# Output bias on VectorE instead of TensorE, and a frequency stage in eight half-column units

## The diff under test

The frequency stage works in 8 units: a unit is one half of the columns (128 of each half of the rows) of a batch. Every product has 256 columns in place of 512, `spec_out` has 4 copies of 512 elements per unit (both parities at once), `conv_out` 4 of 256, and `spectral_product` its 16 instructions with half the elements each. Since the two units of a batch lie in different halves of the buffers, `spec_out` of a unit waits only for the unit but one before, and so does the fold. TensorE runs three forward units ahead. SyncE still moves whole batches.

In the attention output the bias products, the identity copy and the two parts of the bias are gone. VectorE adds the gated bias to the reloaded rows in `x_again` (`add_bias`), ahead of `residual`, which adds them to PSUM as before.

```diff
+UNITS = 2 * B
+COLS = D // 2
...
-        bo_gated = region(T0 + 2048, B * D).rearrange("p (b n) -> p b n", b=B)
-        bo_parts = [arena_r[:, start:start + B * D].rearrange("p (b n) -> p b n", b=B) for start in (T0 + 3072, T0 + 1024)]
-        ident_r = arena_r[:, WQ0 + 1024:WQ0 + 1024 + P]
-
+        bo_gated = region(T0 + 3072, B * D).rearrange("p (b n) -> p b n", b=B)
...
-        def spectral_product(dve, link, b):
+        def spectral_product(dve, link, unit):
...
-            dve.wait_ge(spec_ready, JT * b + JT + 4)
-            join_parities(spec, parity_spec, real)
-            link(join_parities(spec, parity_spec, imag))
+            e = columns(unit)
+            dve.wait_ge(spec_ready, JP * unit + JP + 4)
+            join_parities(spec, parity_spec, real, e)
+            link(join_parities(spec, parity_spec, imag, e))
...
-            s_re, s_im, t0, t1 = spec[:, real], spec[:, imag], tmp[0], tmp[1]
+            shape = [P, JR, 2, COLS]
+            k_re, k_im = (kk_view[:, part, :, e].to_broadcast(shape) for part in (real, imag))
+            s_re, s_im, t0, t1 = spec[:, real, :, e], spec[:, imag, :, e], tmp[0][:, :, :, e], tmp[1][:, :, :, e]
...
-                if b >= 1 and parity == 0:
-                    dve.wait_ge(conv_psum, CT * (b - 1) + CT // 2)
+                if unit >= 2 and parity == 0:
+                    dve.wait_ge(conv_psum, CT * (unit - 2) + CT // 2)
...
-                    sp.wait_ge(conv_ready, CT * b + CT + (parity + 1) * CT // 2)
+                    sp.wait_ge(conv_ready, 2 * CT * b + 2 * CT + (parity + 1) * CT // 2)
...
-            def spec_out(b):
-                for j in range(JT):
-                    act.wait_ge(spec_psum, JT * b + j + 1)
-                    if j == 0:
-                        act.wait_ge(parity_used, b + 1)
-                    copy(parity_spec[:, j].rearrange("p h e -> p (h e)"), ps[:, j % 4]).then_inc(spec_ready, 1)
+            def spec_out(unit):
+                if unit >= 2:
+                    act.wait_ge(parity_used, unit - 1)
+                for j in range(JP):
+                    act.wait_ge(spec_psum, JP * unit + j + 1)
+                    copy(parity_spec[:, 2 * j:2 * j + 2, :, columns(unit)],
+                         ps[:, j].rearrange("p (o h e) -> p o h e", o=2, h=2)).then_inc(spec_ready, 1)
...
-                    copy(k_stage[:, c::CT], ps[:, 4 + c].rearrange("p (h e) -> p h e", h=2)).then_inc(conv_ready, 1)
+                    copy(k_stage[:, c::CT, columns(unit)],
+                         ps[:, 4 + c, 0:D].rearrange("p (h e) -> p h e", h=2)).then_inc(conv_ready, 1)
...
-            act.wait_ge(toep_low, HEADS)
-            copy(ident_r, ident[:]).then_inc(ident_ready, 1)
-            act.wait_ge(bo_ready, 1)
-            copy(bo_parts[0], bo_gated).then_inc(bo_high, 1)
...
-            dve.wait_ge(head_summed, 4 * HEADS)
-            dve.wait_ge(bo_high, 1)
-            tt(bo_parts[1], bo_gated, bo_parts[0].bitcast(F32), ALU.subtract).then_inc(bo_low, 1)
+            def add_bias(b):
+                dve.wait_ge(bo_ready, 1)
+                dve.wait_ge(x_again_in[b % 2], 16 * (b // 2 + 1))
+                tt(x_again[b % 2], x_again[b % 2], bo_gated[:, b:b + 1, :].to_broadcast(ALL), ALU.add).then_inc(x_ready, 1)
...
-                dve.wait_ge(x_again_in[b % 2], 16 * (b // 2 + 1))
+                dve.wait_ge(x_ready, b + 1)
...
+            add_bias(0)
+            add_bias(1)
             residual(0)
             residual(1)
             for b in range(B):
                 if b == B - 1:
                     choose_experts(b - 1)
+                if b + 2 < B:
+                    add_bias(b + 2)
                 centre_logits(b)
...
-            forward(0)
-            forward(1)
-            forward(2, range(JT // 2))
-            inverse(0)
-            forward(2, range(JT // 2, JT))
-            forward(3)
-            for b in range(1, B):
-                inverse(b)
+            for unit in range(3):
+                forward(unit)
+            for unit in range(UNITS):
+                inverse(unit)
+                if unit + 3 < UNITS:
+                    forward(unit + 3)
...
-                if b == 0:
-                    pe.wait_ge(ident_ready, 1)
-                    pe.wait_ge(bo_low, 1)
-                for a in range(4):
-                    for i, part in enumerate(bo_parts):
-                        mm(ps[:, 4 + a].rearrange("p (t d) -> p t d", t=2), ident_r,
-                           part[:, b:b + 1, :].to_broadcast([P, 2, D]), start=i == 0, stop=False)
                 for tb in range(TB):
                     for cc in range(DC):
                         last = mm(ps[:, 4 + tb // 2, (tb % 2) * D:(tb % 2 + 1) * D], yT[:, cc, tb * P:(tb + 1) * P],
-                                  wo_gated[:, b, cc, :], start=False, stop=tb % 2 == 1 and cc == DC - 1)
+                                  wo_gated[:, b, cc, :], start=cc == 0, stop=cc == DC - 1)
```

More of the change, by code:

```diff
@@ L352, in adaln_block, with columns, join_parities @@
         real, imag = slice(0, JR), slice(JR, JT)
-        def join_parities(dst, src, part):
-            even, odd = (parity_tiles(src[:, part], o) for o in range(2))
+        def columns(unit):
+            return slice(unit % 2 * COLS, unit % 2 * COLS + COLS)
+        def join_parities(dst, src, part, e):
+            even, odd = (parity_tiles(src[:, part, :, e], o) for o in range(2))
             mid = part.start + JR // 2
-            nc.vector.tensor_tensor(dst[:, part.start:mid], even, odd, ALU.add)
-            return nc.vector.tensor_tensor(dst[:, mid:part.stop], even, odd, ALU.subtract)
@@ L361, in folded @@
-        def folded(b, parity):
-            return (folded_odd_0, folded_odd_1)[b % 2] if parity else folded_even
-        def spectral_product(dve, link, b):
+            nc.vector.tensor_tensor(dst[:, part.start:mid, :, e], even, odd, ALU.add)
+            return nc.vector.tensor_tensor(dst[:, mid:part.stop, :, e], even, odd, ALU.subtract)
+        def folded(unit, parity):
+            return ((folded_odd_0, folded_odd_1)[unit // 2 % 2] if parity else folded_even)[:, :, :, columns(unit)]
+        def spectral_product(dve, link, unit):
@@ L859, in _ @@
             dve.sem_inc(spec_ready, 4)
-            dve.sem_inc(parity_used, 1)
             dve.sem_inc(k_turned, 64)
@@ L894, in _ @@
             for part in (real, imag):
-                last = join_parities(kk_view, kk_parity_view, part)
+                last = join_parities(kk_view, kk_parity_view, part, slice(0, D))
             link(last)
-            for b in range(B):
-                spectral_product(dve, link, b)
+            for unit in range(UNITS):
+                spectral_product(dve, link, unit)
             stage_end(dve, 1)
@@ L1250, in _, with forward @@
             pe.wait_ge(idft_in, 16)
-            def forward(b, groups=range(JT)):
-                for n in groups:
-                    j, parity = n // 2, n % 2
-                    pe.wait_ge(spec_ready, JT * b + n + 1)
-                    for c in range(parity, CT, 2):
-                        halves = tile_view[:, c::CT, bass.ds(b, 1), 2 * D:3 * D].rearrange("p h o n -> p h (o n)")
-                        last = mm(ps[:, n % 4].rearrange("p (h e) -> p h e", h=2), dft[:, c, j * P:(j + 1) * P], halves,
-                                  start=c == parity, stop=c == CT - 2 + parity)
+            def forward(unit):
+                b = unit // 2
+                for j in range(JP):
+                    pe.wait_ge(spec_ready, JP * unit + j + 1)
+                    for parity in range(2):
+                        for c in range(parity, CT, 2):
+                            e = slice(2 * D + columns(unit).start, 2 * D + columns(unit).stop)
+                            halves = tile_view[:, c::CT, b, e]
+                            last = mm(ps[:, j, parity * D:(parity + 1) * D].rearrange("p (h e) -> p h e", h=2),
+                                      dft[:, c, j * P:(j + 1) * P], halves, start=c == parity, stop=c == CT - 2 + parity)
```

41 lines of the change are left out of this document (19 added, 22 removed).

## The program it belongs to

```python
h = _layernorm(x) * (1 + ca) + sa                    # x: 4 x 1024 x 256
q, k, v = einsum(h, W) + b                           # three projections, 256 channels each
shift_k = irfft(rfft(ssm_k_kernel, 2l) * rfft(k, 2l))[..., :l]
k = shift_k + ssm_k_D[:, None] * k                   # the frequency stage, per channel
kv = kq * vv                                         # products of 8 x 8 channel pairs of each of 32 heads
y = irfft(rfft(kv) * rfft(ssm_kernel)) + kv * D      # the mixing stage, as Toeplitz products
y = (q5 * y).sum(axis=1)
x = x + ga * (y @ Wo.T + bo)                         # the attention output
h = _layernorm(x) * (1 + cb) + sb
x = x + gb * moe(h)                                  # 8 experts, 2 of them per token, capacity 1280
```

## Where the time went without the edit

| | us |
|---|---|
| median of 3 runs | 1245.79 (1243.91 to 1246.58) |
| profiled execution, its own time | 1244.56 |
| its span in the trace | 1242.6 |

### Profiler output for the unedited kernel

The page is one execution under the profiler, slowest core; times in us unless marked ns, Lnnn a source line. Parts: engine busy times, 40 slices in busy tenths (PEclk is TensorE's granted clock), DMA queues, the critical chain, the costliest instruction groups (busy, mean ns, idle before and its releaser), DMA issues.

```text
span 1242.6 us, 16393 instructions
## 1 busy us (share of the span) xinstructions
PE 1133.9 (91%) x5520; PEld 934.8 (75%) x5520; DVE 804.5 (65%) x1476; ACT 417.9 (34%) x746; POOL 546.8 (44%) x404
## 2 busy tenths in 40 slices
PE   6999889679999999999996557999999999999996
PEld 4886334268888888888785446889898989898996
DVE  3664899479999999999436776544544444444443
ACT  3331121123333333332444221244434445344432
POOL 2230000077777777774000004385565656565623
PEclk9999999889999999999986556999999999999999
DMA  7200011254111111112331223553534444434322
GB/s 261 65 1 1 1 34 42 50 173 133 32 32 32 32 32 32 32 32 68 115 123 40 70 70 87 159 147 78 145 61 136 81 122 82 119 77 72 65 47 26
DMA packets 69358, 93.31 MB, mean 75 GB/s; under 512 B 5652, under 2 KB 57620, under 8 KB 69320
## 3 DMA queue, kind: packets, MB, share of 16 engines
q1 hardware_dynamic: 51304, 60.96, 15.7%
q0 software_dynamic: 18016, 31.86, 13.2%
HBM read 65.29 MB, written 23.31 MB: 71 GB/s over the span
## 4 chain that ended last, share of the span: by engine, by line
PE 80%; DVE 12%; DMA 2%; issue 2%; ACT 2%; POOL 1%; SPq 0%; DVEq 0%; POOLq 0%; ACTq 0%
PE ps L1300 27%; PE ps L1446 17%; PE ps L1462 11%; PE ps L1463 6%; DVE arena L368 5%; PE ps L1223 5%; PE ps L1335 2%; PE ps L1268 2%; PE ps L1258 2%; DVE arena L1037 1%; PE ps L1428 1%; PE ps L1356 1%; DMA qkv<-in_w 1%; PE ps L1331 1%; PE ps L1408 1%
## 5 line engine op out<-in xcount | busy, mean ns | idle before, releaser
L1446 PE MATMUL ps<-arena_rounded,w_high 128*128 128x384 f32 (+1 forms) x768 | 211.4, 356 | 2.1 <-DVE arena_rounded L796 2.1
L1300 PE MATMUL ps<-kv_high,toep_high 128*128 128x512 f32 (+1 forms) x512 | 193.9, 379 | 11.3 <-POOL kv_low L565 11.3
L565 POOL TENSOR_TENSOR kv_low<-arena,kv_high 128x512 fp32r<-128x512 f32 x128 | 187.0, 1490 | 38.8 <-ACT kv_high L617 38.8
L1300 PE MATMUL ps<-kv_low,toep_high 128*128 128x512 f32 (+1 forms) x512 | 194.0, 379 | 0.0
L1300 PE MATMUL ps<-kv_high,toep_low 128*128 128x512 f32 (+1 forms) x512 | 193.1, 377 | 0.0
L1154 DVE SCALAR_TENSOR_TENSOR hidden_low<-ps,hidden_high 128x384 fp32r<-128x384 f32 (+1 forms) x192 | 115.6, 602 | 100.1 <-ACT hidden_high L765 99.7
L589 POOL DMA_INDIRECT out<-arena x80 | 126.2, 1578 | 103.7 <-DVE arena L796 96.0
L578 POOL DMA_INDIRECT qkv<-row_scratch,arena x80 | 82.7, 1033 | 195.2 <-DVE arena L1108 169.1
L1446 PEld LDWEIGHTS ps<-arena_rounded,w_high 128*128 128x128 f32 x768 | 140.9, 190 | 13.1 <-issue 2.5
L796 DVE TENSOR_TENSOR arena<-qkv 128x512 f32 (+1 forms) x128 | 136.8, 1127 | 18.9 <-SPq L336 18.9
L765 ACT ACTIVATE hidden_high<-ps 128x384 fp32r<-128x384 f32 (+1 forms) x192 | 101.3, 528 | 126.8 <-PE ps L1446 126.8
(11 more groups left out here) (181 smaller groups left out, 1902.2 us busy)
## 6 DMA issues: line engine op xcount, KB each, us to landing
arena<-ssm_scratch SPq DMA_DIRECT2D x32, 320.0 KB, 3.3
arena<-in_u SPq DMA_DIRECT2D x8, 1024.0 KB, 6.2
qkv<-in_w SPq DMA_DIRECT2D x16, 512.0 KB, 5.1
qkv<-in_w SPq DMA_DIRECT2D x8, 1024.0 KB, 8.6
row_scratch<-qkv SPq DMA_DIRECT2D x4, 1056.0 KB, 4.7
qkv<-arena SPq DMA_DIRECT2D x16, 256.0 KB, 3.4
row_scratch<-arena SPq DMA_DIRECT2D x4, 1024.0 KB, 6.3
out<-qkv SPq DMA_DIRECT2D x4, 1024.0 KB, 8.8
```

Of the source, the lines that this page charges most:

```text
L565: nc.gpsimd.tensor_tensor(kv_parts[s][1][:, quarter], kv_flat[s][:, quarter], kv_parts[s][0][:, quarter].bitcast(F32), ALU.subtract).then_ ...
L1300: last = mm(ps[:, 4 * s + g, (lo - 2 * g) * B * 64:BANK], toep_parts[s][a][:, o * P:(o + 1) * P], kv_parts[s][x][:, src], start=n == 0 and ...
L1446: last = mm(ps[:, f % 4, 0:width], w1_parts[q][a][:, dc * F + f * P:dc * F + (f + 1) * P], xeT_parts[x][dc][:, 0:width], start=dc == 0 and ...
```

## Measured

The kernel now needs 0.78% less time.

The changed kernel takes 1235.63 us (median of 4 runs, 1234.52 to 1236.88), the kernel before 1245.35 us on the same chip (4 runs, 1243.91 to 1246.58). The ratio is 0.9922, with a 95% interval of 0.991 to 0.9935: 9.7 us faster.

A forecast was written before the change was run, and what follows sets the result against it. VectorE was taken to bound the frequency stage between fill and drain, TensorE's chain the attention output. Gains of 2.7 and 7.0 us make 9.7, from 1244.56 to 1234.9; with 1.2 for the median, 1236, range 1231 to 1241.5.

The forecast's parts named there:

- Start of the frequency stage: Frequency stage, first forward unit: half the columns let VectorE start at 120.2 instead of 127.29, 7.1 us earlier.
- VectorE's units: Frequency stage, middle: eight VectorE units of 14.33 us each, so VectorE ends 3.3 us later, at 234.8.
- Rival 2: Frequency stage: VectorE pays whole instruction durations, 15.5 us a unit, shrinking the gain to 0.5 us (1245.3); chance 0.07.
- The drain: Frequency stage, end: last inverse takes 9.16 us including 2.25 of low clock; stage ends at 247.7, gain 2.7 us.
- Rival 3: Last inverse and batches 2 and 3: 256-column products can't lift the clock; 4.9 us slower, 1250.7; chance 0.05.
- Batches 0 and 1: Attention output: without bias products, 3.3 us gained, limited by TensorE's transposes waiting for ScalarE's normalization.
- Batches 2 and 3: Attention output: output products start at low clock, 8.9 and 8.7 us against 10.72 and 10.55; gains 1.8 and 1.9.
- low for 4.0 and 3.5 us: Attention output, products of batches 2 and 3: time at half clock, costing 2.0 and 1.75 us.
- The additions: Attention output: VectorE's four bias additions, 2.29 us each, lie beside other work and cost nothing on the path.
- Rival 1: Last inverse and batches 2 and 3 run without low clock: gain 15.4 us, 1230.4; half of it 1233; chance 0.22.

The follow-up runs named there:

- the filled gap: Changed kernel with five unread fp32 products put into TensorE's idle gap ahead of the last inverse unit; 1232.78 us, ratio 0.9887.
- the frequency stage alone: Changed kernel with the bias products back on TensorE, keeping the eight half-column units; timed twice, 1241.05 us (ratio 0.9954) and 1242.81 us (0.9979).

## Looking back

### Why the prediction was right, point by point

- **Start of the frequency stage.** Forecast 7.1 us earlier, found 6.8 (7.91 us behind the first product for 14.74). The first unit takes 7.19 us in the chain, not the 6.91 of line 1335, which the forecast had borrowed. The copy was as said: 0.72.
- **VectorE's units.** Forecast 14.33 us, eight of them, found 14.29 and no wait. VectorE's end is 122.1 us behind the stage's first product; the forecast's 234.8 - 112.55 is 122.25. Taking the fixed part from rows of the same kind was the step that carried this term.
- **Rival 2** fell. Instructions of 512 elements last 0.69 us and start 0.60 apart. Only where one waits for a semaphore is there 0.15 us between them. The Trainium skill, which the forecast let speak for this rival, says in "VectorE: DVE Perf Modes", section "The DRAIN you can't avoid", that the next operation does not start until the pipe is empty, but the same section adds that a next operation that is not held back starts earlier. The forecast left that out, and the starts 0.09 us ahead of the end before them agree with it. Twice as many instructions cost 2.5 us per batch (28.58 for 26.06), not the 5 of that rival.
- **The drain.** Forecast: the last inverse begins 1.34 us before VectorE's end and takes 9.16. Found: 1.33 and 9.15. The handover took 4.8 us instead of 5.05, since the last copy covers half as much (0.38 us for 0.60). Stage 134.8 us, forecast 135.15; gain 3.15, forecast 2.7. The forecast said that a last inverse at full clock would be worth 2.2 more; the filled gap gave 1.9. The Trainium skill's "TensorE: Matmul & The Clock Gate", section "Why this matters for your kernels", names gaps over about 3 us; those of 4.83, 5.54 and 7.12 us here were each followed by an inverse 2.0 to 3.1 us too long, which agrees.
- **Rival 3** fell. The last two inverses and the output products of batches 2 and 3 have 256 columns alone, and the clock rises from 0.50 to 1.00 within each of them.
- **Batches 0 and 1.** Forecast 3.3 us, found 3.0. TensorE did wait for the normalization, at the place named: 10.61 us from batch 0's residual to the transposes, forecast 10.57. The 0.3 is again 7.19 for 6.91.
- **Batches 2 and 3** were right in sum and wrong in their parts. Forecast 8.9 and 8.7 us for the output products, gains of 1.8 and 1.9. In the first profile they took 8.52 and 10.00. By pieces of the chain: the way from the transposes of batch 0's normalized rows to batch 2's first product grew by 0.5 us (10.63 for 10.11, a router product at a lower clock), from there to batch 3's first product 3.3 us went (17.51 for 20.84), and batch 3 gave 0.55 (10.02 for 10.57). Together 3.4, forecast 3.7. The step that failed is "low for 4.0 and 3.5 us": it took the place of the low stretch relative to the router from one execution, and found were some 3 and 6 us of low clock on these products. That the sum came out within 0.3 us is in part luck. In another execution the same kernel gives 8.6 and 8.4, or 7.0 and 9.8 us.
- **The additions** cost nothing, as forecast, and that was tested. TensorE's idle time per unit was 0.2 us instead of 0.5, its 32 records taking 7.1 us, which changes nothing while VectorE sets the pace.
- **Rival 1**, the kinder clock, was wrong for the last inverse, which took 9.15, 8.86 and 8.86 us in the three profiles of the kernel after, and for batches 2 and 3 it has become a matter of the execution. Over the three profiles the attention output gains 6.4, 9.0 and 9.8 us, where the forecast had 7.0 with bounds of 5.2 and 10.5. What a good execution wins there, the second profile loses at the experts (482.1 us for 479.5 and 478.9). So the sum of 9.7 us, met by the medians of the first measurement (9.7) and nearly by the other two (10.6 and 11.2 by their ratios), owes something to two misses of opposite sign: the attention output gives more on average than forecast, and the experts, which the forecast left out as the same instructions, gave 3 us back in one profile of three.

### What to carry to other kernels

Split a stage into smaller units only where the partner engine waits, at its start and its end: here the middle units cost 2.5 us per batch and bought nothing. Removing work that stands in a low-clock stretch does not remove the stretch; charge what comes next for it, and give the term a range over where the stretch falls. An idle gap of TensorE ahead of work on the path can be filled with products that nobody reads; compare it by the granted clock behind the gap, since 2 us can't be told from the time of a kernel whose executions differ by up to 7 us. And compare it in several traces, with a gap left unfilled beside it: behind the experts' gap the clock was full in two traces with nothing in it.

### What the runs showed of the hardware that was not expected

- A gap of only 1.8 us, in an expert stage whose clock was 1.00 over the 8 us up to the gap's end, was followed by a mean clock of 0.79 to 0.80 over 13 us in five traces, of 0.87 to 0.88 in five and of 1.00 in two. Filled, in one trace, it was followed by 1.00. The Trainium skill's figure of about 3 us, cited above, would have let this gap pass; whether the low clock comes from the gap at all stays open.
- Low stretches move against the work between executions of one kernel by enough to change a burst of 32 records of 256 columns from 7.01 to 8.64 us (batch 2) or from 8.43 to 10.00 (batch 3). With the bias products in front, the times of both together moved by less than 0.15 us over four traces, two of the kernel before and two of the frequency stage alone (10.59 to 10.73 and 10.44 to 10.56). Why they hold still there stays open.
- Two measurements of one kernel, with intervals of 0.994 to 0.9967 and 0.9969 to 0.9988, did not overlap. They were taken on two chips; whether that is the reason is open.
